# Moving the second layer norm of a fused attention and expert block from VectorE to ScalarE

## The chip, the core and the metric

The kernel runs on one core of a Trainium2 chip. The metric is the device time of one execution in microseconds (us), lower is better. The engines are named as in the profile: PE is TensorE (PEld is its weight load), DVE is VectorE, ACT is ScalarE, POOL is GpSimd, SP is SyncE. All sizes below are rows by columns, f32 unless said otherwise.

## The reference

A gated cross-attention block on 32 sequences of 64 tokens with 128 features, followed by a gated mixture of experts. The change touches only how the second `_layernorm` is applied.

```python
def _layernorm(x, axis=-1, eps=1e-05):
    m = jnp.mean(x, axis=axis, keepdims=True)
    v = jnp.var(x, axis=axis, keepdims=True)
    return (x - m) / jnp.sqrt(v + eps)

# attention: 16 heads of 8, softmax over 64 keys, output projection w_o
x = x + jnp.tanh(g_xattn[0]) * _L0_xattn_ref(_layernorm(x), ctx_1024, w_q, w_k, w_v, w_o)
# experts: logits = xf @ Wr + expert_bias, the top 2 of 8 by softmax, and a shared expert;
#   h = silu(gate) * up; out = sum_e rw * (h @ Wd) + silu(xf @ Sg) * (xf @ Su) @ Sd
x = x + jnp.tanh(g_ffn[0]) * _L0_ffn_ref(_layernorm(x), Wr, Wg, Wu, Wd, Sg, Su, Sd, expert_bias)
```

## The kernel before

The 2048 token rows are cut into 16 tiles of 128 rows (two sequences each). The kernel is one software pipeline written out by hand: for every engine a function `step(s, k)` lists what that engine does in step `s`, and `run_steps` calls it for all steps. Each engine works through its list in order. Different tiles are at different stages in one step: with tile `s` in the attention scores, tile `s + 1` is being projected, tile `s - 1` goes through the second half of attention, tile `s - 2` through the second norm, the gate and up projections and the router, and tile `s - 3` through the down projection. In the first steps and in the last ones a part of the stages is empty. Below, step n is the one in which tile n has its scores, so tile 0 has its second norm applied in step 2 and tile 15 in step 17.

What one step does around the second norm:

- At the end of the step ahead, DVE has written the first residual (`first_residual`, L491) and the mean and variance of each row (`second_stats`, `second_mean`, L498 and L504; the tile `mv` of the profile is `mv1` or `mv2`). POOL makes the inverse root from it in two operations (`second_inverse_root`: `ve` L386, `rstd` L390).
- DVE applies the norm, `x2ln = (x - mean) * rstd` (`second_norm`, L508), as the first thing of its step, ahead of the second residual of an older tile (L549) and of the maximum over the scores (`row_max`, L467).
- PE transposes `x2ln` into PSUM (`second_norm_transposed`, L665). On PE this stands behind the scores (L620) and the projections of the next tile (L604 to L608), and ahead of the denominators and the weighted values of tile `s - 1` (L642, L653).
- ACT rounds the transposed tile to `x2h` (`copy_second_norm`, L309), the first thing of its step; ahead of it in ACT's list stand the four copies of the values (`vx`, L289) of the step before, behind it the keys (`kT`, L278). DVE takes the rest, `x2l` (L513), behind `row_max` in its list. PE then runs the gate and up projections in three passes each (L669 to L671), first 384 columns (f = 0), later 256 columns (f = 1). The up projection with f = 1 waits for `hu` of f = 0 (DVE, L544).
- DVE goes on behind `x2l` with the two shifts (L474), `rden` (L481), `oT`, the router's logits, `sg` (L535), `top` and `hu` (L544).
- POOL goes on behind `rstd` with the router of tile `s - 3` (`top_p` L406, `top_atf` L410, `pick` L415), the inverse root of the first norm, the router's weights `rw` (L423), the weighing of the hidden products `hw` (L222, twice) and the masked keys `km` (L396). PE transposes `hw` (L692), ACT copies it (`hT`, L321), and PE does the down projection (L702).

Of the kernel before, what the change touches and what calls it, by code (L numbers as in the profile page):

```python
# [30 lines left out]
ALU = mybir.AluOpType  # L31
ACT = mybir.ActivationFunctionType
AX = mybir.AxisListType

P = 128
# [24 lines left out]
def block_kernel(nc, x, ctx_x, consts_a, consts_b, w_ffn, out):  # L60
# [5 lines left out]
    with ExitStack() as stack:  # L66
        def sbuf(name, shape, dt=F32):
            return stack.enter_context(nc.sbuf_tensor(name, shape, dt))

        def sem(name):  # L70
            return stack.enter_context(nc.semaphore(name))
# [10 lines left out]
        pows = sbuf("pows", [P, 4])  # L82
# [6 lines left out]
        bias = cb[:, B_BIAS:B_BIAS + EXPERTS]  # L89
        wo = cb[:, B_O:B_O + P]  # L90

        x_all = sbuf("x_all", [P, n_tiles, P])
# [15 lines left out]
        mv2 = sbuf("mv2", [P, 2])  # L108
        ve2 = sbuf("ve2", [P, 1])
        rstd2 = sbuf("rstd2", [P, 1])  # L110
        x2ln = sbuf("x2ln", [P, P])
        x2h = sbuf("x2h", [P, P], F32R)
        x2l = sbuf("x2l", [P, P], F32R)
# [36 lines left out]
        tanh_done, gates_ready = sem("tanh_done"), sem("gates_ready")  # L150
# [9 lines left out]
        rden_done, pv_ready = sem("rden_done"), sem("pv_ready")  # L160
        oT_ready, y1_ready, x1_done = sem("oT_ready"), sem("y1_ready"), sem("x1_done")
        st2_done, mv2_ready, ve2_done, rstd2_ready = sem("st2_done"), sem("mv2_ready"), sem("ve2_done"), sem("rstd2_ready")
        x2ln_ready, x2T_ready, x2h_ready, x2l_ready = sem("x2ln_ready"), sem("x2T_ready"), sem("x2h_ready"), sem("x2l_ready")
        g_ready = [sem("g_ready0"), sem("g_ready1")]
        u_ready = [sem("u_ready0"), sem("u_ready1")]
# [20 lines left out]
        def exists(t):  # L186
            return 0 <= t <= last

        def tile_of(array, t):
            return array[:, bass.ds(t, 1), :].rearrange("p o d -> p (o d)")  # L190

        def in_register(t):
            return not isinstance(t, int)
# [63 lines left out]
        def _(act):  # L257
# [45 lines left out]
            def copy_probs(t, k, c):  # L303
                act.wait_ge(pT_ready[c], t + 1)
                act.copy(pT[:, 4 * c:4 * c + 4, :], s_banks[c].rearrange("p (c t) -> p c t", t=P)).then_inc(pT_copied[c], 1)  # L305

            def copy_second_norm(t, k):
                act.wait_ge(x2T_ready, t + 1)
                act.copy(x2h[:], X2T).then_inc(x2h_ready, 1)  # L309
# [13 lines left out]

            def step(s, k):
                if exists(k - 2):
                    copy_second_norm(s - 2, k - 2)
                if exists(k + 1):
                    copy_keys(s + 1, k + 1)
                if k == -1:
                    copy_queries(0, 0)  # L330
                    gate_factors()
                if exists(k):
                    exponentials(s, k, 0)
                if exists(k - 2):
                    tanh(s - 2, k - 2, 0)
                if exists(k):
                    exponentials(s, k, 1)
                if exists(k + 1) and k >= 0:
                    copy_queries(s + 1, k + 1)
                if k in (0, 1):  # L340
                    round_weights(k)
                if exists(k):
                    copy_probs(s, k, 0)
                if exists(k - 3):
                    copy_products(s - 3, k - 3, 0)
                if exists(k - 2):
                    top_ratio(s - 2, k - 2)
                if exists(k - 3):
                    copy_products(s - 3, k - 3, 1)
                if exists(k):  # L350
                    copy_probs(s, k, 1)
                if exists(k - 2):
                    tanh(s - 2, k - 2, 1)
                if exists(k + 1):
                    copy_values(s + 1, k + 1)

            run_steps(act, step)

        @block.gpsimd
        def _(pool):  # L360
# [18 lines left out]
                inverse_root(t, mv1, ve1[:], rstd1[:, bass.ds(t, 1)], mv1_ready, ve1_done, rstd1_ready)  # L379

            def second_inverse_root(t):
                inverse_root(t, mv2, ve2[:], rstd2[:], mv2_ready, ve2_done, rstd2_ready)

            def inverse_root(t, mv, ve, rstd, mv_ready, ve_done, rstd_ready):
                pool.wait_ge(mv_ready, t + 1)
                pool.tensor_tensor(ve, mv[:, 1:2], pows[:, 2:3], ALU.add).then_inc(ve_done, 1)  # L386
                if in_register(t):
                    pool.wait_ge(pows_ready, 1)
                pool.wait_ge(ve_done, t + 1)
                pool.tensor_tensor(rstd, ve, pows[:, 0:1], ALU.pow).then_inc(rstd_ready, 1)  # L390
# [55 lines left out]
        def _(dve):  # L446
# [51 lines left out]
                dve.bn_stats(st2[:], tile_of(x_all, t)).then_inc(st2_done, 1)  # L498

            def second_mean(t, k):  # L500
                if in_register(t):
                    dve.wait_ge(gates_ready, 1)
                dve.wait_ge(st2_done, t + 1)
                dve.bn_aggr(mv2[:], st2[:]).then_inc(mv2_ready, 1)  # L504

            def second_norm(t, k):
                dve.wait_ge(rstd2_ready, t + 1)
                dve.tensor_scalar(x2ln[:], tile_of(x_all, t), mv2[:, 0:1], rstd2[:, 0:1], ALU.subtract, ALU.mult) \  # L508
                   .then_inc(x2ln_ready, 1)

            def second_norm_rest(t, k):
                dve.wait_ge(x2h_ready, t + 1)
# [37 lines left out]
                                         ALU.mult, ALU.add).then_inc(out_ready, 1)  # L550

            def step(s, k):
                if exists(k - 2):
                    second_norm(s - 2, k - 2)
                if exists(k - 4):
                    second_residual(s - 4, k - 4)
                if exists(k):
# [246 lines left out]
```

## Time and profile before

| what | value |
|---|---|
| time, median of 3 runs | 148.95 us (148.46 to 149.34) |
| the profiled execution's own time | 148.23 us |
| its span in the profile | 146.5 us |
| PE busy, share of the span | 135.1 us, 92% |
| DVE busy | 119.5 us, 82% |
| POOL busy | 97.8 us, 67% |
| ACT busy | 86.2 us, 59% |
| TensorE clock granted | 1.00 of full speed |

The profile is of one execution. What lies around its span (148.23 less 146.5) is 1.73 us of start and end that no engine's work fills. PE's busy time is modelled and includes waits between pipelined matmuls, so that 92% isn't PE at its peak. PE, DVE and ACT records of neighbours on one engine overlap by some hundredths of a microsecond: an instruction's end is its start plus its duration.

### The profile page before, as it was taken

The numbers are of one execution on the slowest core, as the hardware profiler recorded it, in microseconds if no ns is written. First come the engines' busy times: TensorE is split into PE (matmuls) and PEld (weight loads), VectorE is DVE, ScalarE is ACT, GpSimd is POOL, SyncE is SP. The second block draws the span as 40 slices with busy tenths as digits, with TensorE's granted clock in tenths as the row PEclk, the third lists the DMA queues.
The fourth block names the chain that finished last, engine by engine and source line by source line (L and its number), as shares of the span: only waits on it lengthen the run. The fifth ranks groups of instructions, "written<-read, shape, count | busy, mean of one in ns | idle before, by whom it ended". The sixth has DMA issues, their size and how long they took to land.

```text
span 146.5 us, 4722 instructions
## 1 busy us (share of the span) xinstructions
PE 135.1 (92%) x1800; PEld 115.7 (79%) x1800; DVE 119.5 (82%) x338; ACT 86.2 (59%) x262; POOL 97.8 (67%) x235
## 2 busy tenths in 40 slices
PE   7939899999999999999999999999999999997953
PEld 7929697679797979798989797988888887885733
DVE  4036478999999999999999999999999989977520
ACT  2316584939393939494857575766757584633510
POOL 1062756297969696969696877878695956467670
DMA  5981011010101010010101020201000000000000
GB/s 137 278 359 45 4 36 39 2 40 4 56 4 44 10 40 18 22 36 21 37 24 37 3 57 0 60 0 58 0 18 7 18 0 22 0 22 0 18 18 18
DMA packets 5493, 5.91 MB, mean 40 GB/s; under 512 B 608, under 2 KB 4832, under 8 KB 5472
## 3 DMA queue, kind: packets, MB, share of 16 engines
q1 hardware_dynamic: 4896, 4.31, 9.7%
q10 hardware_dynamic: 576, 1.31, 2.8%
q8 instruction: 14, 0.23, 0.7%
q14 instruction: 7, 0.06, 0.1%
HBM read 4.57 MB, written 1.05 MB: 38 GB/s over the span
## 4 chain that ended last, share of the span: by engine, by line
ACT 39%; DVE 39%; issue 6%; POOL 5%; PE 5%; DMA 4%; ACTq 0%; DVEq 0%; POOLq 0%
ACT probs L301 14%; DVE row_max L467 13%; ACT pT L305 9%; DVE probs L474 7%; ACT hT L321 6%; ACT th L313 6%; DVE sg L535 5%; DMA x_all<-x 4%; DVE x2ln L508 3%; DVE x_all L549 2%; DVE x2l L513 2%; ACT e L317 2%; DVE hu L544 2%; DVE mv L463 2%; ACT qT L281 1%
## 5 line engine op out<-in xcount | busy, mean ns | idle before, releaser
L301 ACT ACTIVATE probs<-probs,rstd 128x512 f32<-128x512 f32 x32 | 22.8, 720 | 14.6 <-DVE probs L474 14.6
L467 DVE TENSOR_REDUCE row_max<-ps_s 128x16 f32<-128x1024 f32 x16 | 19.5, 1219 | 5.4 <-PE ps_s L620 5.4
L222 POOL TENSOR_TENSOR hw<-hu,rw 128x384 f32<-128x384 f32 (+1 forms) x32 | 22.5, 725 | 1.3
L702 PE MATMUL ps_o<-we,hT 128*128 128x128 f32 x160 | 20.5, 275 | 0.2 <-ACT hT L321 0.2
L474 DVE TENSOR_TENSOR probs<-ps_s,row_max 128x512 f32<-128x512 f32 x32 | 20.5, 682 | 0.1
L628 PE MATMUL ps_s<-cb,probs 128*128 128x128 f32 x128 | 19.9, 278 | 0.1
L390 POOL TENSOR_TENSOR rstd<-ve,pows 128x1 f32<-128x1 f32 x32 | 17.9, 559 | 2.5
L702 PEld LDWEIGHTS ps_o<-we,hT 128*128 128x128 f32 x160 | 19.2, 191 | 0.4 <-issue 0.4
L305 ACT COPY pT<-ps_s 128x512 f32<-128x512 f32 x32 | 19.2, 604 | 0.3 <-PE ps_s L628 0.2
L309 ACT CAST x2h<-ps_g 128x128 fp32r<-128x128 f32 x16 | 4.3, 267 | 25.0 <-PE ps_g L665 25.0
L396 POOL TENSOR_TENSOR km<-kT,ca 128x512 f32<-128x512 f32 x16 | 16.7, 1042 | 2.6 <-ACT kT L278 2.6
L400 POOL TENSOR_TENSOR den<-e,pows 128x1 f32<-128x1 f32 x16 | 3.1, 192 | 22.6 <-ACT e L317 22.6
L544 DVE TENSOR_TENSOR hu<-sg,ps_u 128x384 f32<-128x384 f32 (+1 forms) x32 | 15.6, 488 | 2.1
L535 DVE SCALAR_TENSOR_TENSOR sg<-th,ps_g 128x384 f32<-128x384 f32 (+1 forms) x32 | 15.4, 482 | 2.2 <-ACT th L313 0.6
L321 ACT COPY hT<-ps_s 128x384 f32<-128x384 f32 (+1 forms) x32 | 14.0, 437 | 4.2 <-PE ps_s L692 4.2
L628 PEld LDWEIGHTS ps_s<-cb,probs 128*128 128x128 f32 x128 | 14.2, 141 | 2.7 <-ACT probs L301 1.7
L313 ACT ACTIVATE th<-ps_g 128x384 f32<-128x384 f32 (+1 forms) x32 | 14.3, 448 | 2.8 <-PE ps_g L671 2.7
L481 DVE RECIPROCAL rden<-ps_o 128x128 f32<-128x128 f32 x16 | 15.2, 950 | 0.5 <-PE ps_o L653 0.5
L415 POOL TENSOR_SCALAR pick<-cb,top_atf,top_p 128x8 f32<-128x8 f32 x32 | 13.2, 418 | 1.7
L669 PE MATMUL ps_g<-we_lo,x2h 128*128 128x384 f32 (+1 forms) x32 | 13.0, 405 | 1.0 <-DVE x2l L513 0.9
L620 PE MATMUL ps_s<-km,qT 32*64 32x256 f32 x256 | 11.0, 399 | 3.1 <-POOL km L396 2.5
L289 ACT COPY vx<-ps_qkv 64x64 f32<-64x64 f32 x64 | 13.4, 209 | 0.6
(70 smaller groups left out, 318.7 us busy)
## 6 DMA issues: line engine op xcount, KB each, us to landing
ctx<-ctx_x SPq DMA_DIRECT2D x14, 128.0 KB, 2.2
out<-x_all SPq DMA_DIRECT2D x16, 64.0 KB, 1.5
x_all<-x ACTq DMA_DIRECT2D x1, 768.0 KB, 10.0
we<-w_ffn SPq DMA_DIRECT2D x1, 576.0 KB, 9.9
we<-w_ffn SPq DMA_DIRECT2D x1, 388.0 KB, 6.9
ca<-consts_a SPq DMA_DIRECT2D x1, 258.0 KB, 3.2
ctx<-ctx_x ACTq DMA_DIRECT2D x2, 128.0 KB, 5.5
x_all<-x ACTq DMA_DIRECT2D x1, 256.0 KB, 5.9
```

The source lines that it names most:

```text
L222: eng.tensor_tensor(hw[:, part[f]].rearrange("p (e f) -> p e f", f=FE), hu[:, part[f]].rearrange("p (e f) -> p e f", f=FE), rw[:, e0:e1].r ...
L301: act.activation(half, half, ACT.Exp, scale=rstd1[:, bass.ds(t, 1)]).then_inc(probs_ready[c], 1)
L305: act.copy(pT[:, 4 * c:4 * c + 4, :], s_banks[c].rearrange("p (c t) -> p c t", t=P)).then_inc(pT_copied[c], 1)
L313: act.activation(th[:, part[f]], ps_g[:, 0:width[f]], ACT.Tanh, scale=0.5).then_inc(th_ready[f], 1)
L321: act.copy(hT[:, chunks[f][0]:chunks[f][-1] + 1, :], hT_bank(f).rearrange("p (c t) -> p c t", t=P)).then_inc(hT_copied[f], 1)
L390: pool.tensor_tensor(rstd, ve, pows[:, 0:1], ALU.pow).then_inc(rstd_ready, 1)
L467: dve.tensor_reduce(row_max[:].rearrange("p (q h) -> p q h", h=4), ps_s[:, :, 0:4 * SEQ].rearrange("p q (h k) -> p q h k", k=SEQ), AX.X, A ...
L474: dve.tensor_tensor(probs[:, k % 2, heads, :].rearrange("p (q h) k -> p q h k", h=4), ps_s[:, 2 * c:2 * c + 2, 0:4 * SEQ].rearrange("p q ( ...
L535: dve.scalar_tensor_tensor(sg[:, part[f]], th[:, part[f]], 1.0, ps_g[:, 0:width[f]], ALU.add, ALU.mult).then_inc(sg_done[f], 1)
L544: dve.tensor_tensor(hu[:, part[f]], sg[:, part[f]], ps_u[:, 0:width[f]], ALU.mult) \
L628: mm = pe.transpose(s_banks[c][:, P * i:P * (i + 1)], probs[:, k % 2, h:h + 2, :].rearrange("p h k -> p (h k)"), ident)
L702: mm = pe.matmul(Y2, hT[:, c, :], we[:, E_D + P * c:E_D + P * (c + 1)], start=(c == 0), stop=(c == CHUNKS - 1))
```

## The change

`x2ln` is no longer made by DVE. It is rewritten as `x * rstd + shift` with `shift = -mean * rstd`, one value per row. POOL makes `shift2` right behind `rstd`, as one operation on 128 rows by 1 column with two per-row factors (`mv2[:, 0:1]` times `rstd2` times -1). ACT then applies both in one activation (`Identity`, with a per-row scale and a per-row bias), placed in its list ahead of the rounding to `x2h`. Two waits come with it: POOL waits for the `x2ln` of the tile before ahead of a new `rstd2`, and DVE waits for the `shift2` of the tile before ahead of a new `mv2`.

```diff
@@ ACT
+            def second_norm(t, k):
+                act.wait_ge(shift2_ready, t + 1)
+                act.activation(x2ln[:], tile_of(x_all, t), ACT.Identity, scale=rstd2[:, 0:1],
+                               bias=shift2[:, 0:1]).then_inc(x2ln_ready, 1)
+
...
             def step(s, k):
                 if exists(k - 2):
+                    second_norm(s - 2, k - 2)
                     copy_second_norm(s - 2, k - 2)
@@ POOL
             def second_inverse_root(t):
+                if t >= 1:
+                    pool.wait_ge(x2ln_ready, t)
                 inverse_root(t, mv2, ve2[:], rstd2[:], mv2_ready, ve2_done, rstd2_ready)
+                pool.wait_ge(rstd2_ready, t + 1)
+                pool.tensor_scalar(shift2[:], mv2[:, 0:1], rstd2[:], pows[:, 1:2], ALU.mult, ALU.mult) \
+                    .then_inc(shift2_ready, 1)
@@ DVE
             def second_mean(t, k):
-                if in_register(t):
-                    dve.wait_ge(gates_ready, 1)
+                if k >= 1:
+                    dve.wait_ge(shift2_ready, t)
                 dve.wait_ge(st2_done, t + 1)
                 dve.bn_aggr(mv2[:], st2[:]).then_inc(mv2_ready, 1)
-
-            def second_norm(t, k):
-                dve.wait_ge(rstd2_ready, t + 1)
-                dve.tensor_scalar(x2ln[:], tile_of(x_all, t), mv2[:, 0:1], rstd2[:, 0:1], ALU.subtract, ALU.mult) \
-                   .then_inc(x2ln_ready, 1)
...
             def step(s, k):
-                if exists(k - 2):
-                    second_norm(s - 2, k - 2)
                 if exists(k - 4):
                     second_residual(s - 4, k - 4)
```

How the lists of the engines change, in a full step. A row is the line, the operation, what it writes and reads, and in brackets the semaphores that it waits for; the kernel after has its own line numbers.

ACT before, from the last copy of the attention probabilities of one step into the next step:

```order
L305 COPY pT<-ps_s 128x512 [waits pT_ready1]
L313 ACTIVATE th<-ps_g 128x256 [waits g_ready1]
L289 COPY vx<-ps_qkv 64x8x8 [waits pv_ready]
L289 COPY vx<-ps_qkv 64x8x8 x3
L309 CAST x2h<-ps_g 128x128 [waits x2T_ready]
L278 COPY kT<-ps_qkv 128x128 [waits qkv_ready]
L301 ACTIVATE probs<-probs,rstd 128x512 [waits shifted0,rstd1_ready]
```

ACT after, the same place:

```order
L307 COPY pT<-ps_s 128x512 [waits pT_ready1]
L320 ACTIVATE th<-ps_g 128x256 [waits g_ready1]
L291 COPY vx<-ps_qkv 64x8x8 [waits pv_ready]
L291 COPY vx<-ps_qkv 64x8x8 x3
L311 ACTIVATE x2ln<-x_all,shift,rstd 128x128 [waits shift2_ready]
L316 CAST x2h<-ps_g 128x128 [waits x2T_ready]
L280 COPY kT<-ps_qkv 128x128 [waits qkv_ready]
L303 ACTIVATE probs<-probs,rstd 128x512 [waits shifted0,rstd1_ready]
```

One activation has come in between the copies of the values and `x2h`; nothing else has moved on ACT. The number of table loads stays at one.

POOL before, around the inverse root of the second norm:

```order
L400 TENSOR_TENSOR den<-e,pows 128x1 [waits e21_ready]
L402 TENSOR_TENSOR top_p<-den,pows 128x1 [waits den2_done]
L386 TENSOR_TENSOR ve<-mv,pows 128x1 [waits mv2_ready]
L390 TENSOR_TENSOR rstd<-ve,pows 128x1 [waits ve2_done]
L406 TENSOR_TENSOR top_p<-e,top_p 128x1 [waits p1_done]
L410 CAST top_atf<-top_at 128x8 [waits top_ready]
```

POOL after:

```order
L413 TENSOR_TENSOR den<-e,pows 128x1 [waits e21_ready]
L415 TENSOR_TENSOR top_p<-den,pows 128x1 [waits den2_done]
L399 TENSOR_TENSOR ve<-mv,pows 128x1 [waits mv2_ready,x2ln_ready]
L403 TENSOR_TENSOR rstd<-ve,pows 128x1 [waits ve2_done]
L394 TENSOR_SCALAR shift<-mv,rstd,pows 128x1 [waits rstd2_ready]
L419 TENSOR_TENSOR top_p<-e,top_p 128x1 [waits p1_done]
L423 CAST top_atf<-top_at 128x8 [waits top_ready]
```

One operation has come in, and all of the router's work and the weighing stand behind it. On DVE the row of L508 is gone from between the mean of the first norm (L463) and the second residual (L549). The order of PE's and SP's lists is the same.

## Rows read from the trace of the kernel before

**Rows 1.** Busy time of each engine in one full step (instructions in brackets).

```profile
83.03:90.61 7.58, 7.58 (x110) 6.55 (x109) 7.26 (x22) 5.08 (x16) 5.87 (x15) 1.00 0.11 29
```

The columns are PE, PEld, DVE, ACT and POOL, then the granted clock, the DMA share and GB/s.

**Rows 2.** The chain that ended last, one piece: start, length, what.

```profile
82.78 0.23 DVE x2ln L508
```

**Rows 3.** Timeline of one full step: start, duration, engine, line, operation.

```profile
80.08 0.56 DVE L544 TENSOR_TENSOR hu<-sg,ps_u 128x384 f32<-128x384 f32 x1
...
80.69 0.39 PE L669 MATMUL ps_u<-we_lo,x2h 128*128 128x256 f32 x1
...
81.81 0.55 POOL L390 TENSOR_TENSOR rstd<-ve,pows 128x1 f32<-128x1 f32 x1
...
83.19 1.21 DVE L467 TENSOR_REDUCE row_max<-ps_s 128x16 f32<-128x1024 f32 x1
...
83.63 0.15 PEld L665 LDWEIGHTS ps_g<-cb,x2ln 128*128 128x128 f32 x1
...
84.05 0.27 ACT L309 CAST x2h<-ps_g 128x128 fp32r<-128x128 f32 x1 [1.62 <-PE ps_g L665]
...
84.34 0.29 DVE L513 TENSOR_TENSOR x2l<-ps_g,x2h 128x128 fp32r<-128x128 f32 x1
```

**Rows 4.** Timeline of the same step, POOL's weighing and PE's transposes of it.

```profile
84.64 1.41 POOL L222 TENSOR_TENSOR hw<-hu,rw 128x384 f32<-128x384 f32 x2
...
86.60 0.71 PE L692 MATMUL ps_s<-cb,hw 128*128 128x128 f32 x5
```

**Rows 5.** Timeline of step 2, where tile 0 is normed.

```profile
22.26 0.56 POOL L390 TENSOR_TENSOR rstd<-ve,pows 128x1 f32<-128x1 f32 x1
...
22.85 0.35 DVE L508 TENSOR_SCALAR x2ln<-x_all,mv,rstd 128x128 f32<-128x128 f32 x1 [0.48 <-POOL rstd L390]
...
23.50 0.14 PEld L665 LDWEIGHTS ps_g<-cb,x2ln 128*128 128x128 f32 x1
...
23.92 0.27 ACT L309 CAST x2h<-ps_g 128x128 fp32r<-128x128 f32 x1 [1.20 <-PE ps_g L665]
...
24.24 0.28 DVE L513 TENSOR_TENSOR x2l<-ps_g,x2h 128x128 fp32r<-128x128 f32 x1
```

**Rows 6.** Timeline of step 3, where tile 1 is normed.

```profile
29.19 0.55 POOL L390 TENSOR_TENSOR rstd<-ve,pows 128x1 f32<-128x1 f32 x1
...
30.32 0.14 PEld L665 LDWEIGHTS ps_g<-cb,x2ln 128*128 128x128 f32 x1
...
31.25 0.28 DVE L513 TENSOR_TENSOR x2l<-ps_g,x2h 128x128 fp32r<-128x128 f32 x1
```

**Rows 7.** Timeline of step 16, where tile 14 is normed.

```profile
127.25 0.55 POOL L390 TENSOR_TENSOR rstd<-ve,pows 128x1 f32<-128x1 f32 x1
...
127.91 0.34 DVE L508 TENSOR_SCALAR x2ln<-x_all,mv,rstd 128x128 f32<-128x128 f32 x1
```

**Rows 8.** Timeline of step 17, where tile 15 is normed.

```profile
133.52 0.55 POOL L390 TENSOR_TENSOR rstd<-ve,pows 128x1 f32<-128x1 f32 x1
...
134.10 0.35 DVE L508 TENSOR_SCALAR x2ln<-x_all,mv,rstd 128x128 f32<-128x128 f32 x1
...
134.56 0.14 PEld L665 LDWEIGHTS ps_g<-cb,x2ln 128*128 128x128 f32 x1 [0.61 <-issue]
...
134.93 0.27 ACT L309 CAST x2h<-ps_g 128x128 fp32r<-128x128 f32 x1 [2.13 <-PE ps_g L665]
```

**Rows 9.** The chain at the end: a handover on POOL and the two picks.

```profile
139.37 0.10 issue
139.46 0.80 POOL pick L415 x2
```

**Rows 10.** Groups of instructions by shape: count, busy us, mean ns, idle before.

```profile
L400 POOL TENSOR_TENSOR den<-e,pows 128x1 f32<-128x1 f32 x16 | 3.1, 192 | 22.6 <-ACT e L317 22.6
...
L317 ACT ACTIVATE e<-top 128x1 f32<-128x1 f32 x16 | 5.0, 315 | 0.0
...
L270 ACT ACTIVATE g_half<-g_tanh 128x1 f32<-128x1 f32 x1 | 0.2, 203 | 0.0
```

More of the change, by code:

```diff
@@ L110, in block_kernel @@
         rstd2 = sbuf("rstd2", [P, 1])
+        shift2 = sbuf("shift2", [P, 1])
         x2ln = sbuf("x2ln", [P, P])
@@ L162, in block_kernel @@
         st2_done, mv2_ready, ve2_done, rstd2_ready = sem("st2_done"), sem("mv2_ready"), sem("ve2_done"), sem("rstd2_ready")
+        shift2_ready = sem("shift2_ready")
         x2ln_ready, x2T_ready, x2h_ready, x2l_ready = sem("x2ln_ready"), sem("x2T_ready"), sem("x2h_ready"), sem("x2l_ready")
```

## The prediction, made before the changed kernel ran

> **What bounds the kernel now.** I read four views. The busy time by windows gives the size of a step: full steps repeat every 7.58 us, DVE is busy for 7.26 of them, ACT for 5.08 and POOL for 5.87 [rows 1]. DVE looks like the bound, and the chain that ended last does run through `x2ln` on DVE in every full step, for 0.23 us each time [rows 2]. Read alone, that promises a gain from taking it off DVE.
>
> The timeline of one step says otherwise, and I trust it more. The reader should look at what `x2l` waited for. Ahead of it on DVE stands `row_max`, which ends at 83.19 + 1.21 = 84.40. From ACT it needs `x2h`, which ends at 84.05 + 0.27 = 84.32, and `x2l` starts at 84.34 [rows 3]. So the two releasers are almost level, and the gap of 0.02 behind `x2h` is that of a handover: where DVE certainly sat waiting for another engine, the gap is 22.82 to 22.85, 0.03 [rows 5]. The chain view picked one of the two, `row_max`. The other is a ring of its own: `x2l`, then DVE's work down to `hu` (ends 80.08 + 0.56 = 80.64), then PE's up projection, which starts 0.05 later at 80.69, then on PE without a break the down projection, the scores and the projections, the weights of `x2ln` at 83.63, `x2h` at 84.05 and the next `x2l` at 84.34 [rows 3]. The ring closes in 7.58 us, and `x2ln` on DVE isn't in it: PE takes `x2ln` only when its own list has come to it.
>
> In four places `x2ln` does decide. In step 2, DVE stood idle for 0.48 us for `rstd` and made `x2ln` at 22.85 [rows 5]. In step 3 there is little room ahead of PE's 30.32 [rows 6]. In steps 16 and 17 no projections are left ahead of the transpose: `x2ln` ends at 134.10 + 0.35 = 134.45 and PE loads it at 134.56 [rows 8], and step 16 has the same shape [rows 7].
>
> **The change part by part.**
>
> *Removed:* 0.23 us of DVE in each step [rows 2]. In a full step it lets `row_max` start a little earlier, but `x2l` still waits for `x2h`. I count nothing. What hides it is PE's run from 80.69 to 83.63; were `row_max` really the releaser, it would be worth up to 0.23 a step (a rival below).
>
> *Added,* one after the other, from the end of `rstd` on POOL to the end of `x2ln`:
> - the handover on POOL ahead of an operation with two per-row factors, 0.10, and the operation itself. The nearest row is `pick`, two in 0.80 us, so 0.40 [rows 9]; it has 8 columns and `shift2` has one, so I take 0.39. From below: an addition of 128 rows by 1 costs 0.192 [rows 10].
> - the handover to ACT, 0.03 [rows 5].
> - the activation on 128 x 128 with two per-row operands. `x2h`, without any, takes 0.27 [rows 3]. One per-row operand costs 0.315 - 0.203 = 0.11 [rows 10], two 0.22, so 0.49. From below: 0.27, if they cost nothing.
>
> R = 0.10 + 0.39 + 0.03 + 0.49 = 1.01, with rounding 1.02. I compute with 1.02. The lower bound is 0.10 + 0.19 + 0.03 + 0.27 = 0.59. Before, the same distance was 0.38 in step 17 (134.07 to 134.45) [rows 8] and 0.45 in step 16 (127.80 to 128.25) [rows 7].
>
> The Trainium skill (VectorE: DVE Perf Modes, section on the TRN2 errata) puts a ScalarE operation from SBUF to SBUF at 224 cycles plus one per element at 1.2 GHz, 0.29 us for 128. By it R would be 0.82 and the total below 1.0 us in place of 1.8. The sum doesn't use it; I keep to the rows.
>
> *A full step:* `rstd` ends at 82.36 [rows 3], so `x2ln` would end at 83.38. PE needs about 0.11 from its end to the weights (134.45 to 134.56 [rows 8]), so 83.49, against 83.63. Hidden, with 0.14 to spare. On ACT the waiting activation stands in a gap of 1.62 us [rows 3], and behind it only `x2h` and `kT`, which wait for PE anyway. On POOL the whole router and `hw` move back by about 0.5. `hw` ends at 86.05, and PE's transposes start at 86.60 [rows 4]; the last two of the five come later still, so that is hidden too, barely. POOL itself has 7.58 - 5.87 = 1.7 us of idle time a step. The new wait of POOL for the `x2ln` of the tile before, and of DVE for `shift2`, are over by about 7 us when they are asked. Full steps: 0.
>
> *Step 2* (tile 0, no second wait on PE, so 0.05 as behind `hu` [rows 3]): `rstd` ends at 22.82, `x2ln` at 23.84, weights at 23.89. With PE idle ahead of it, `x2h` starts 0.37 later (134.56 to 134.93 [rows 8]), 24.26, ends 24.53, and `x2l` starts at 24.55 against 24.24 [rows 5]: **+0.31**. `row_max` being early doesn't help, `x2l` being behind it.
>
> *Step 3:* everything on DVE down to `mv2` follows `x2l` back to back, so `rstd` ends at 29.74 + 0.31 = 30.05, `x2ln` at 31.07, weights at 31.18 (30.32 before), `x2h` ends at 31.82 and `x2l` starts at 31.84 against 31.25 [rows 6]: +0.59 in all, that is **+0.28** more. From there the ring above carries the delay on: it has no slack to absorb it.
>
> *Step 16:* 1.02 - 0.45 = **+0.57**. Behind the transpose on PE stand the denominators and weighted values of the last tile, for which DVE waits. *Step 17:* 1.02 - 0.38 = **+0.64**; here each engine waits for the one ahead. In step 15 the delay of `x2ln` ends in a wait for `probs` that is there now; I count 0.
>
> Sum: 0.31 + 0.28 + 0.57 + 0.64 = **+1.80 us**, or in general 4 R - 2.28. On the profiled execution's own 148.23 that gives 150.03; this execution ran 0.72 below the median of the three timed runs, so for the median I add to 148.95 and forecast **150.7 us**.
>
> **The rivals.**
>
> *A, faster:* `row_max` and not `x2h` releases `x2l`, and DVE sets the pace. Then each of the 11 full steps gives back 0.23: 1.80 - 2.53 = -0.73, 148.2 us. For it: the chain view [rows 2] and DVE's 7.26 of 7.58 [rows 1]. The Trainium skill (Perfetto Trace Analysis, section Identifying the Most-Contended Engine) says to optimize the engine with the highest occupancy first, which speaks for this rival. Against it: the 0.02 between `x2h` and `x2l`. It decides from the point where `x2h` would come more than 0.2 ahead of `x2l`; it comes 0.02 ahead. Chance 0.06.
>
> *B, much slower:* R is above 1.15, and PE waits for `x2ln` in each full step as well. With R = 1.30 the four places cost 4 x 1.30 - 2.28 = 2.92, and 11 steps 0.15 each 1.65: +4.6, 153.5 us. For it: only 0.14 of room, and `hw` on POOL is as near. Against it: it takes a third more than the pick on POOL, or more than 0.6 on ACT. Chance 0.09.
>
> *C, no change:* both new operations are near their lower bounds. With R = 0.59 steps 2 and 3 cost nothing, steps 16 and 17 cost 0.14 and 0.21: +0.35, 149.3 us; step 3 may even win back some 0.2, since `x2l` there was held by DVE's list (`x2h` was over at 30.32 + 0.42 + 0.27 = 31.01, `x2l` began at 31.25 [rows 5, 6]): +0.1, 149.1 us. It holds up to R = 0.75 (+0.7). Chance 0.13.
>
> **How the numbers follow.** The forecast, R between 0.75 and 1.15, has the chance 0.72 and spans +0.7 to +2.3: 149.7 to 151.3 us. 0.5% of 148.95 is 0.74 us, about what a measurement of this kernel can tell from no change, as its runs spread from 148.46 to 149.34. Slower by more than that are the forecast and B, 0.81; within it C, 0.13; faster A, 0.06. The range takes in C down to 149.1 and adds 0.4 to the forecast's upper end for the spread of the runs: 149.1 to 151.7. It leaves out A and most of B.
>
> **What would show it.** In the profile after: a full step still takes 7.58 us, and in it `x2l` starts 0.02 to 0.03 behind the end of `x2h`, with DVE idle for a moment ahead of `row_max` or of `x2l`; `shift2` takes about 0.39 and `x2ln` on ACT about 0.49; `x2ln` ends more than 0.11 ahead of PE's weight load in full steps and directly ahead of it in steps 2, 3, 16 and 17, where PE's idle time is put down to ACT. The start of `x2l` of tile 2 is 0.6 later than before, and that of tile 13 too. I am wrong if the period has changed, in either direction, or if the first two tiles don't set the pipeline back, because something in step 3 has slack that I took for none.

## The result, and the profile after

The changed kernel takes 152.0 us (median; 150.92 to 152.08), against 149.04 (148.46 to 149.34) for the kernel before beside it: a ratio of 1.018, with a 95% interval of 1.0125 to 1.023. One execution of 157.73 us, at a mean clock of 0.85, is left out of the comparison. Timed again later, the same kernel gave 1.0165 (1.012 to 1.021). So the change makes the kernel slower by 1.2 to 2.3%, or 1.9 to 3.4 us. The forecast was 150.7, in a range up to 151.7. On the 148.95 us that it was made for, the ratio of 1.018 gives 151.6, just inside the range; the median of 152.0 itself lies 0.3 above it. The side was right and the size too small.

The profiled execution of the changed kernel took 150.92 us, with a span of 149.1 against 146.5. The first view is the busy time of each engine in windows, first in a full step, then near the end. The columns are the window, its length, PE, PEld, DVE, ACT and POOL, the granted clock, the DMA share and GB/s.

```profile
83.03:90.61 7.58, 7.58 (x114) 6.55 (x113) 7.19 (x21) 5.56 (x18) 6.18 (x16) 1.00 0.11 29
136.00:139.00 3.00, 1.72 (x8) 1.47 (x9) 0.29 (x1) 1.21 (x3) 2.59 (x7) 0.94 0.08 22
139.00:142.00 3.00, 3.00 (x16) 2.88 (x15) 2.01 (x8) 1.32 (x4) 1.30 (x5) 0.50 0.00 0
```

Against [rows 1], ACT has gained 0.48 us in a step and POOL 0.31, and DVE has lost 0.07. The window has the length of one full step in both kernels. The last row holds what the forecast didn't have: from 139 to 142 us the granted clock is 0.50, which is the 1.2 GHz level, where the profile before shows 1.00 throughout:

```profile
136.00:139.00 3.00, 2.85 (x19) 2.22 (x18) 1.65 (x7) 1.91 (x5) 1.84 (x4) 1.00 0.00 0
139.00:142.00 3.00, 1.52 (x13) 1.20 (x11) 0.95 (x3) 0.00 (x0) 2.63 (x7) 1.00 0.08 22
```

The timeline of the same full step as in [rows 3], in the changed kernel (start, duration, engine, line, operation):

```profile
82.57 0.55 POOL L403 TENSOR_TENSOR rstd<-ve,pows 128x1 f32<-128x1 f32 x1
83.22 0.34 POOL L394 TENSOR_SCALAR shift<-mv,rstd,pows 128x1 f32<-128x1 f32 x1
83.34 0.32 DVE L557 SCALAR_TENSOR_TENSOR x_all<-ps_o,g_half,x_all 128x128 f32<-128x128 f32 x1
83.59 0.49 ACT L311 ACTIVATE x2ln<-x_all,shift,rstd 128x128 f32<-128x128 f32 x1 [0.53 <-POOL shift L394]
83.79 1.23 DVE L480 TENSOR_REDUCE row_max<-ps_s 128x16 f32<-128x1024 f32 x1
84.27 0.14 PEld L671 LDWEIGHTS ps_g<-cb,x2ln 128*128 128x128 f32 x1
...
84.69 0.27 ACT L316 CAST x2h<-ps_g 128x128 fp32r<-128x128 f32 x1 [0.60 <-PE ps_g L671]
84.99 0.29 DVE L521 TENSOR_TENSOR x2l<-ps_g,x2h 128x128 fp32r<-128x128 f32 x1
```

The chain that ended last, in the same step, at PE's scores:

```profile
83.06 0.62 PE ps_s L626 x16
```

`x2h` ends at 84.69 + 0.27 = 84.96 and `x2l` starts 0.03 later, as the ring wants it. DVE's work ahead of `row_max` ends at 83.34 + 0.32 = 83.66, and `row_max` starts at 83.79: DVE now waits there for the scores, which end at 83.06 + 0.62 = 83.68. `row_max` starts 1.20 ahead of `x2l`, where it started 1.15 ahead before [rows 3], so nearly all that the edit took off DVE has turned into waiting. It ends at 83.79 + 1.23 = 85.02, as close to the start of `x2l` as `x2h` does; which of the two holds it is decided by the experiments, not by this view. `x2ln` ends at 83.59 + 0.49 = 84.08, 0.19 ahead of PE's weights.

Step 17 in the changed kernel, beside [rows 8]:

```profile
134.34 0.18 DVE L517 BATCH_NORM_AGGREGATE mv<-st 128x2 f32<-128x6 f32 x1
...
134.67 0.19 POOL L399 TENSOR_TENSOR ve<-mv,pows 128x1 f32<-128x1 f32 x1 [0.36 <-DVE mv L517]
...
135.96 0.49 ACT L311 ACTIVATE x2ln<-x_all,shift,rstd 128x128 f32<-128x128 f32 x1 [1.88 <-POOL shift L394]
136.60 0.30 PE L671 MATMUL ps_g<-cb,x2ln 128*128 128x128 f32 x1 [1.16 <-ACT x2ln L311]
137.23 0.29 DVE L521 TENSOR_TENSOR x2l<-ps_g,x2h 128x128 fp32r<-128x128 f32 x1 [1.41 <-ACT x2h L316]
```

PE, ACT and DVE each stand idle for more than a microsecond, one waiting for the next.

To see where 2.6 us of span come from I took the start of `x2l` of each tile from both traces and subtracted:

| place | before | after | later by | added here | forecast |
|---|---|---|---|---|---|
| tile 0, step 2 | 24.24 | 24.51 | 0.27 | 0.27 | 0.31 |
| tile 1, step 3 | 31.25 | 31.90 | 0.65 | 0.38 | 0.28 |
| tile 13, step 15 | 122.24 | 122.86 | 0.63 | 0 | 0 |
| tile 14, step 16 | 129.03 | 130.31 | 1.28 | 0.65 | 0.57 |
| tile 15, step 17 | 135.23 | 137.23 | 2.00 | 0.72 | 0.64 |
| end of the span | 146.5 | 149.1 | 2.6 | 0.6 | 0 |

`rstd` of tile 0 ends at 22.81 us before and at 22.82 after, so its 0.27 come in behind that. From tile 1 to tile 13 nothing is added in twelve steps. The four places of the forecast give 2.0 us in place of 1.8, and behind tile 15 another 0.6 comes in, where the clock is low: from `x2l` of tile 15 to the end it is 11.83 us in place of 11.22.

### The profile page after: what moved, and what is told of

Same layout as the page of the kernel before. It is cut to its first block, busy times and chain, and to the rows that moved or that the text cites. A ratio compares the mean times of both kernels' runs of the same rounds, so it can differ in the third digit from the quotient of the medians.

```text
span 149.1 us, 4768 instructions
## 1 busy us (share of the span) xinstructions
PE 136.2 (91%) x1800; PEld 117.2 (79%) x1800; DVE 118.1 (79%) x322; ACT 93.7 (63%) x278; POOL 102.6 (69%) x251
## 4 chain that ended last, share of the span: by engine, by line
PE 69%; DVE 11%; POOL 7%; DMA 4%; ACT 4%; issue 3%; ACTq 0%; POOLq 0%
PE ps_o L708 10%; PE ps_s L634 8%; PE ps_s L626 6%; PE ps_s L698 5%; PE ps_o L648 5%; PE ps_g L675 4%; DMA x_all<-x 4%; PE ps_u L675 4%; PE ps_o L659 4%; PE ps_qkv L610 3%; PE ps_u L677 3%; PE ps_u L676 3%; PE ps_g L676 2%; PE ps_g L677 2%; DVE probs L487 2%
## 5 line engine op out<-in xcount | busy, mean ns | idle before, releaser
L708 PEld LDWEIGHTS ps_o<-we,hT 128*128 128x128 f32 x160 | 19.7, 195 | 0.4 <-issue 0.4
L311 ACT ACTIVATE x2ln<-x_all,shift,rstd 128x128 f32<-128x128 f32 x16 | 7.9, 492 | 11.0 <-POOL shift L394 11.0
L428 POOL TENSOR_SCALAR pick<-cb,top_atf,top_p 128x8 f32<-128x8 f32 x32 | 12.5, 399 | 1.7
```

Source lines behind the costliest of these rows:

```text
L708: mm = pe.matmul(Y2, hT[:, c, :], we[:, E_D + P * c:E_D + P * (c + 1)], start=(c == 0), stop=(c == CHUNKS - 1))
```

## Experiments

My theory was a ring through PE and ACT that sets the full step, with a slack of one or two tenths for `x2ln`, and a price of 4R - 2.28 at the ends, R being the time from the end of `rstd` to the end of `x2ln`. Rival 1: DVE is the bound, and its gain was eaten by something else. Rival 2: the loss is spread, or comes from the clock or from the added waits.

### Change only the full steps, or only the ends

`x2ln` is made by ACT (with `shift2` on POOL) for some tiles, and by DVE for the others. POOL's new wait stays for every tile behind tile 0, and DVE's from the first shift on. The cut shows ACT's part beside the changed kernel and DVE's beside the kernel before.

```diff
+        on_act = lambda t: 2 <= t <= 13          # first kernel
+        on_act = lambda t: not 2 <= t <= 13      # second kernel
...
@@ ACT
+                if exists(k - 2) and on_act(k - 2):
+                    second_norm(s - 2, k - 2)
@@ DVE
-                if exists(k - 2):
+                if exists(k - 2) and not on_act(k - 2):
                     second_norm(s - 2, k - 2)
```

> Tiles 0, 1, 14 and 15 are normed on DVE as before, tiles 2 to 13 on ACT as after. Ring theory (a full step is set by the ring DVE hu, PE, ACT x2h, DVE x2l, and only the four places at the ends cost time): as fast as the kernel before, within 0.3 us of it, with full steps of 7.58 us. DVE theory (DVE sets the pace, the change gains in full steps and loses more at the ends): 2.5 us faster than before, full steps of 7.35 us. Theory that ACT and POOL cost time in full steps too: slower than before by 1 us or more.

> The reverse: tiles 0, 1, 14 and 15 on ACT with shift2 from POOL as after, tiles 2 to 13 on DVE as before. Ring theory: the whole loss of the changed kernel, x2l of tile 15 about 2.0 us later than before, time 2.6 us above before. DVE theory: slower than the changed kernel by 2.5 us, so 5 us above before. Theory that the loss lies in the full steps: no slower than before.

The first, changed in the full steps alone, took 148.69 us, a ratio of 0.997 (0.993 to 1.002): no difference. The second, changed at tiles 0, 1, 14 and 15 alone, took 152.01, a ratio of 1.023 (1.016 to 1.031), like the whole change. So the loss sits in the four places, and in the full steps the edit neither costs nor gives. In the first kernel tile 15 is normed by DVE with both new waits in place, and its `x2l` comes 0.14 later behind that of tile 14 than before (6.333 against 6.196). The timeline of the first kernel, `x2h` of one full step, its `x2l` and the next:

```profile
46.03 0.27 ACT L321 CAST x2h<-ps_g 128x128 fp32r<-128x128 f32 x1 [0.60 <-PE ps_g L685]
...
46.33 0.29 DVE L533 TENSOR_TENSOR x2l<-ps_g,x2h 128x128 fp32r<-128x128 f32 x1
...
53.91 0.29 DVE L533 TENSOR_TENSOR x2l<-ps_g,x2h 128x128 fp32r<-128x128 f32 x1
```

The period is 7.58, and `x2h` ends at 46.30, 0.03 ahead of `x2l`. The second kernel's trace has one blemish: one full step of 7.94 in place of 7.58, in which 0.36 is lost in a way that the profile doesn't explain. (Three of the kernels below have one such step too, of 7.66, 7.66 and 7.82.) In the same trace the clock is low at 12 to 14 us, near the start and not near the end:

```profile
12.00:14.00 2.00, 2.00 (x11) 2.00 (x11) 1.51 (x4) 1.37 (x3) 0.94 (x1) 0.50 0.21 66
```

This settles what the 0.6 us behind tile 15 are. In this trace, and in those of two kernels below that also have ACT's `x2ln` at the ends and the low stretch near the start (two shifts; no added waits), the way from `x2l` of tile 15 to the end is 11.22 us, as in the kernel before. In both traces of the changed kernel, with the low stretch at 139 us, it is 11.83 and 11.94. What the clock takes at the end it takes near the start instead: `x2l` of tile 0 stands at 25.5 to 25.9 us in those three traces and at 24.5 in the changed kernel's.

### Less and more work on DVE

The strongest test of rival 1 is to take the 0.23 us off DVE without adding anything anywhere, and then to add them once more.

```diff
@@ no x2ln for tiles 2 to 13: PE transposes what tile 1 left
-                if exists(k - 2):
+                if exists(k - 2) and made(k - 2):        # made: not 2 <= t <= 13
                     second_norm(s - 2, k - 2)
...
-                pe.wait_ge(x2ln_ready, t + 1)
+                pe.wait_ge(x2ln_ready, sum(1 for i in range(t + 1) if made(i)))
@@ the other kernel: x2ln twice, the first one into a tile that nobody reads
                 dve.wait_ge(rstd2_ready, t + 1)
+                if 2 <= t <= 13:
+                    dve.tensor_scalar(x2more[:], tile_of(x_all, t), mv2[:, 0:1], rstd2[:, 0:1], ALU.subtract, ALU.mult)
```

> The kernel before, with x2ln left out for tiles 2 to 13 (PE transposes the x2ln of tile 1 again and waits for nothing; the output of these tiles is not the reference's). DVE is relieved and nothing is put in its place: the most that moving x2ln away could gain in full steps. Ring theory: 0 to 0.3 us faster than before, full steps still 7.56 to 7.58 us, x2l starts 0.02 to 0.03 behind the end of x2h. DVE theory: 2.5 us faster, full steps 7.35 us.

> The kernel before, with x2ln made twice on DVE for tiles 2 to 13 (the first one into a tile that nobody reads). DVE gets 0.23 us more per full step. Ring theory: row_max and x2h are level to 0.03 us before, so now row_max releases x2l and the step grows by about 0.20, to 7.78 us: 2.2 to 2.5 us slower. If DVE had real slack in full steps: no change. Together with the run that leaves x2ln out it brackets the slack of DVE from both sides.

Without `x2ln` the kernel took 148.8 us, a ratio of 0.998 (0.993 to 1.003). Had rival 1 held, twelve tiles at 0.23 would have given 2.8 us (2.5 by the eleven steps that the forecast counted). The timeline of it, one step and the next `x2l`:

```profile
45.96 0.27 ACT L312 CAST x2h<-ps_g 128x128 fp32r<-128x128 f32 x1 [1.63 <-PE ps_g L668]
...
46.26 0.29 DVE L516 TENSOR_TENSOR x2l<-ps_g,x2h 128x128 fp32r<-128x128 f32 x1
...
53.84 0.29 DVE L516 TENSOR_TENSOR x2l<-ps_g,x2h 128x128 fp32r<-128x128 f32 x1
```

46.26 to 53.84 is 7.58: nothing gained, and `x2l` stands 0.03 behind `x2h` (45.96 + 0.27 = 46.23). With `x2ln` twice it took 152.2, a ratio of 1.024 (1.017 to 1.031), and the timeline shows a longer step:

```profile
45.78 1.21 DVE L468 TENSOR_REDUCE row_max<-ps_s 128x16 f32<-128x1024 f32 x1
46.91 0.28 DVE L516 TENSOR_TENSOR x2l<-ps_g,x2h 128x128 fp32r<-128x128 f32 x1
...
54.71 0.28 DVE L516 TENSOR_TENSOR x2l<-ps_g,x2h 128x128 fp32r<-128x128 f32 x1
```

Here the step is 7.80, 0.21 longer, and `x2l` starts as `row_max` ends (neighbours on DVE overlap by some hundredths). So DVE's list and the one through PE and ACT are level: of the 0.23 us added to DVE 0.21 are paid, and the 0.23 taken from it give nothing. The chain view, which names one of two releasers, can't show that.

### Is PE's place for the transpose the next limit?

In this kernel too `x2ln` isn't made for tiles 2 to 13; PE's transpose of these tiles moves ahead of the projections, so that `x2h` comes early.

```diff
                 if exists(k):
                     scores(s, k)
+                if exists(k - 2) and not made(k - 2):
+                    second_norm_transposed(s - 2, k - 2)
                 if exists(k + 1):
                     projections(s + 1, k + 1)
...
-                if exists(k - 2):
+                if exists(k - 2) and made(k - 2):
                     second_norm_transposed(s - 2, k - 2)
```

> As the run that leaves x2ln out for tiles 2 to 13, and PE transposes x2ln ahead of the projections for these tiles, not behind them (the output of these tiles is not the reference's). x2h comes 0.7 us earlier and can no longer hold x2l. Ring theory: the next thing in the ring is the scores, for which row_max waits; they were 0.04 us off, so full steps become 7.54 us, 0.3 to 0.5 us faster than before. Theory that x2h alone held DVE back: full steps of 7.35 us, 2.5 us faster.

The timeline of one full step, and the next `x2l`:

```profile
44.32 0.42 PE L623 MATMUL ps_s<-km,qT 32*64 32x256 f32 x8
44.39 0.32 DVE L552 SCALAR_TENSOR_TENSOR x_all<-ps_o,g_half,x_all 128x128 f32<-128x128 f32 x1
...
44.84 1.23 DVE L470 TENSOR_REDUCE row_max<-ps_s 128x16 f32<-128x1024 f32 x1
...
45.03 0.27 ACT L312 CAST x2h<-ps_g 128x128 fp32r<-128x128 f32 x1 [0.92 <-PE ps_g L668]
...
45.99 0.28 DVE L516 TENSOR_TENSOR x2l<-ps_g,x2h 128x128 fp32r<-128x128 f32 x1
...
53.51 0.28 DVE L516 TENSOR_TENSOR x2l<-ps_g,x2h 128x128 fp32r<-128x128 f32 x1
```

`x2h` now ends 0.69 ahead of `x2l`, and the step is 7.52, 0.07 shorter and no more. DVE is free at 44.39 + 0.32 = 44.71, PE's scores end at 44.32 + 0.42 = 44.74 and `row_max` starts at 44.84: the next limit is again PE's list, by way of the scores. The ratio is 0.996 (0.991 to 1.002), so even this kernel, which leaves the norm out, can't be told from the kernel before. That `x2h` comes early gains only these 0.07 us a step: two ways lead from PE to `x2l`, by `x2h` and by the scores and `row_max`, and they differ by no more. In full steps there was next to nothing for the change to win.

### How much room x2ln has in a full step

The changed kernel, with the shift made twice, one after the other.

```diff
@@ POOL, beside the changed kernel
                 pool.wait_ge(rstd2_ready, t + 1)
+                pool.tensor_scalar(shift_first[:], mv2[:, 0:1], rstd2[:], pows[:, 1:2], ALU.mult, ALU.mult) \
+                    .then_inc(first_done, 1)
+                pool.wait_ge(first_done, t + 1)
                 pool.tensor_scalar(shift2[:], mv2[:, 0:1], rstd2[:], pows[:, 1:2], ALU.mult, ALU.mult) \
                     .then_inc(shift2_ready, 1)
```

> The changed kernel with shift2 made twice in a row on POOL (the first into a tile that nobody reads): the way from rstd to x2ln grows by 0.34 + 0.10 = 0.44 us. Ring theory: in full steps of the changed kernel x2ln ends 0.19 ahead of the weight load, of which the handover takes 0.11, so 0.07 is absorbed and each of 11 full steps grows by 0.37 to 7.95 us; the four places cost 0.44 each: 4.1 + 1.8, about 5.8 us above the changed kernel. Theory that the way has much slack in full steps: 1.8 us above it.

It took 156.9 us (two executions, 156.8 and 156.97), a ratio of 1.057 (1.055 to 1.059). The timeline of one full step, POOL first, then ACT, PE and DVE, and the next `x2l`:

```profile
47.45 0.34 POOL L396 TENSOR_SCALAR shift_first<-mv,rstd,pows 128x1 f32<-128x1 f32 x1
47.89 0.34 POOL L399 TENSOR_SCALAR shift<-mv,rstd,pows 128x1 f32<-128x1 f32 x1
...
48.26 0.49 ACT L313 ACTIVATE x2ln<-x_all,shift,rstd 128x128 f32<-128x128 f32 x1 [0.97 <-POOL shift L399]
...
48.39 0.39 PE L619 MATMUL ps_qkv<-ctx,wq 128*128 128x128 f32 x2
48.90 0.30 PE L676 MATMUL ps_g<-cb,x2ln 128*128 128x128 f32 x1
...
49.24 0.27 ACT L318 CAST x2h<-ps_g 128x128 fp32r<-128x128 f32 x1 [0.48 <-PE ps_g L676]
...
49.53 0.29 DVE L526 TENSOR_TENSOR x2l<-ps_g,x2h 128x128 fp32r<-128x128 f32 x1 [0.28 <-ACT x2h L318]
...
57.43 0.29 DVE L526 TENSOR_TENSOR x2l<-ps_g,x2h 128x128 fp32r<-128x128 f32 x1 [0.29 <-ACT x2h L318]
```

The second shift adds 47.89 - 47.45 = 0.44 to R, and the step grows from 7.585 to 7.90, by 0.315. So the room was 0.44 - 0.315 = 0.12 us. I had expected less, with steps of 7.95 and a loss of 5.8 us against the changed kernel's 152.0; it was 4.9. The lines of the changed kernel agree with the room: from the end of `x2ln` to `x2l` it is 0.91 us in its full step (84.08 to 84.99) and 0.78 in step 17 (136.45 to 137.23), where nothing is to spare. This is rival B's mechanism: `x2ln` holds PE up (PE's projections end at 48.39 + 0.39 = 48.78 and the transpose starts at 48.90, and ACT and DVE wait for it), and it would begin at R = 0.97 + 0.12, about 1.1.

### The two new waits

At three of the four places the time between two `x2l` held about 0.13 us that R doesn't explain, so I took both waits out of the changed kernel. They are not needed for the order: each is implied by a longer way round through the other engines.

```diff
@@ POOL
-                if t >= 1:
-                    pool.wait_ge(x2ln_ready, t)
@@ DVE
-                if k >= 1:
-                    dve.wait_ge(shift2_ready, t)
```

> The changed kernel without the two waits that came with it: POOL no longer waits for x2ln of the tile before ahead of rstd2, DVE no longer for shift2 of the tile before ahead of mv2 (DVE's x2l of the tile before, which is ahead in its list, already follows both). In the trace of the changed kernel these two made mv2 later by 0.05 us and ve by another 0.07 to 0.08 in steps 3, 16 and 17. Wait theory: 0.12 to 0.14 us come back in each of the three places, x2l of tile 15 starts 1.6 us later than before instead of 2.0, full steps stay at 7.58 us, and time falls by 0.4 us against the changed kernel at the same granted clock. Theory that waits that are long over cost nothing, and the shortfall of the prediction lies in the durations of shift2 and x2ln: no change.

The changed kernel itself ran once more beside it:

> The changed kernel once more, to have executions at every granted clock. Of 30 executions of the kernel before, 11 had a mean granted clock of 0.998 to 1.000 and a span of 146.4 to 146.7, 7 had 0.986 to 0.988 and 146.5 to 147.8, 12 had 0.972 to 0.977 and 148.0 to 148.6; of 5 of the changed kernel none was above 0.989. Theory that the dips come by themselves, whatever the kernel: some executions of the changed kernel reach 1.000 too, with a span 2.0 us above before, 148.6; and at each clock level the difference to before is 2.0 us. Theory that PE's waits at the ends of the changed kernel cause the dips: none above 0.99 again, and the loss stays near 2.7 us.

| time between two `x2l` | changed (first profile) | without the waits | difference |
|---|---|---|---|
| tile 0 to tile 1 | 7.388 | 7.251 | 0.137 |
| tile 13 to tile 14 | 7.447 | 7.312 | 0.135 |
| tile 14 to tile 15 | 6.923 | 6.790 | 0.133 |
| full step (mean) | 7.585 | 7.584 | 0 |

That is 0.41 us in all, and with the second profile of the changed kernel 0.40. Where it is lost shows in the timeline of step 16. In the changed kernel, the index search and the mean of the second norm on DVE, and `ve` on POOL:

```profile
127.29 0.16 DVE L539 FIND_INDEX8 top_at<-top,logits 128x8 uint32<-128x8 f32 x1
127.42 0.18 DVE L517 BATCH_NORM_AGGREGATE mv<-st 128x2 f32<-128x6 f32 x1
...
127.74 0.19 POOL L399 TENSOR_TENSOR ve<-mv,pows 128x1 f32<-128x1 f32 x1 [0.23 <-DVE mv L517]
```

and without the waits:

```profile
128.37 0.16 DVE L535 FIND_INDEX8 top_at<-top,logits 128x8 uint32<-128x8 f32 x1
128.45 0.16 DVE L513 BATCH_NORM_AGGREGATE mv<-st 128x2 f32<-128x6 f32 x1
128.69 0.19 POOL L397 TENSOR_TENSOR ve<-mv,pows 128x1 f32<-128x1 f32 x1
```

From the start of the index search to that of `ve` it is 0.45 with the waits and 0.32 without: 0.05 ahead of `mv`, 0.02 in its duration, 0.06 between its end and `ve`. All fifteen tiles that have the two waits show the same three differences, and POOL's 0.06 is missing where DVE alone has its wait (the kernel of the next section). In neither case does the wait hold anything up by its condition, which had been met some microseconds before. The time comes and goes with the second wait; what the engine does in it the trace doesn't show. The kernel without the waits took 150.85 us (1.0115; 1.0077 to 1.0152), the changed one beside it 151.61 (1.0165; 1.012 to 1.021). The 0.76 between the medians is more than 0.41; some of the rest is that all ten executions without the waits had a mean clock of 0.987 to 0.989, and three of the eight others 0.977. Of the executions at 0.985 to 0.989 alone the median spans are 149.1 and 149.7. The profiled span is no shorter, 149.3 against 149.1: its low stretch lies near the start, where it takes more than at the end.

### POOL's part and DVE's wait alone

The kernel before, with `shift2` made on POOL although nobody reads it, and DVE's wait for it.

```diff
@@ POOL, beside the kernel before
                 inverse_root(t, mv2, ve2[:], rstd2[:], mv2_ready, ve2_done, rstd2_ready)
+                pool.wait_ge(rstd2_ready, t + 1)
+                pool.tensor_scalar(shift2[:], mv2[:, 0:1], rstd2[:], pows[:, 1:2], ALU.mult, ALU.mult) \
+                    .then_inc(shift2_ready, 1)
@@ DVE
-                if in_register(t):
-                    dve.wait_ge(gates_ready, 1)
+                if k >= 1:
+                    dve.wait_ge(shift2_ready, t)
```

> The kernel before, with shift2 made on POOL for every tile and read by nobody; x2ln stays on DVE. It measures what the added POOL operation costs by standing ahead of the router and the weighing. Ring theory: nothing, within 0.3 us of before, full steps 7.58 us. Rival (the delay of hw reaches PE): 0.1 or more in each step, over 1 us slower.

It took 149.43 us, a ratio of 1.0085 (1.0055 to 1.0115), where I had expected no difference beyond 0.3 us. Its full steps are 7.58, so in them the router and the weighing, pushed back on POOL, are indeed hidden. The profiled span is 147.6, 1.0 above the usual 146.6 at full clock, and it is 147.6 to 147.7 in all three executions at that clock, so the loss repeats. Against the profile before (146.5) it loses 0.15 ahead of `x2l` of tile 0, 0.09 in step 3, 0.41 between tiles 1 and 2, 0.23 between tiles 11 and 12, 0.08 in step 17 and 0.26 behind `x2l` of tile 15. The 0.15 says little, as the other kernels with DVE's `x2ln` for tile 0 have its `x2l` at 23.95 to 24.32 us. The 0.09 and 0.08 fit the wait; step 16 shows none of it, as `x2ln` stood there behind `hu` on DVE and not directly behind `rstd`. The 0.26 comes in at the end, where `hT` follows `x2l` of tile 15 0.38 later than before: there POOL's pushed-back work does reach the end, as long as `x2l` itself is on time. The largest piece is this, on DVE behind the `x2l` of tile 1:

```profile
34.15 0.54 DVE L540 SCALAR_TENSOR_TENSOR sg<-th,ps_g 128x384 f32<-128x384 f32 x1
34.61 0.16 DVE L530 MAX8 top<-logits 128x8 f32<-128x8 f32 x1
35.20 0.56 DVE L549 TENSOR_TENSOR hu<-sg,ps_u 128x384 f32<-128x384 f32 x1 [0.43 <-issue]
```

DVE stands for 0.43 us ahead of `hu`, and "issue" says that nothing it waits for is seen to come late: PE had finished the up projection of f = 0 before. It isn't there in the steps behind. It has nearly the size of the stall in the step of 7.94 above. Its cause stays open.

### Keeping PE busy in step 17

If the 0.6 us behind tile 15 come from the low clock, and the clock fell because PE was half idle in 136 to 139 us (1.72 of 3.00 busy), extra matmuls there should win it back.

`keep_warm(n, bank)` issues `n` matmuls of zeros into a PSUM bank that nobody reads then.

```diff
@@ PE, beside the changed kernel
+                if k == last + 2:
+                    keep_warm(5, s_banks[0])
                 if exists(k - 2):
                     second_norm_transposed(s - 2, k - 2)
+                if k == last + 2:
+                    keep_warm(3, s_banks[0])
```

> The changed kernel with 5 matmuls of zeros on PE ahead of the transpose of x2ln of tile 15 and 3 behind it, into a PSUM bank that is free by then. In the profile of the changed kernel the granted clock fell to 0.50 from 139 to 142 us, behind PE's waits for this tile. Clock theory: with PE busy in these waits the clock stays at 1.00 to the end and 0.6 us come back. If the fall has another cause, or the matmuls are in the way of the transpose: no gain or up to 0.3 us slower.

It took 151.96 us, a ratio of 1.023 (1.018 to 1.028): nothing won. In its trace the clock holds at 1.00 up to 144 us, and then it falls all the same:

```profile
142.00:144.00 2.00, 0.53 (x5) 0.34 (x4) 0.39 (x2) 0.00 (x0) 1.77 (x5) 1.00 0.11 33
144.00:146.00 2.00, 1.78 (x11) 1.33 (x11) 0.00 (x0) 0.84 (x2) 0.37 (x1) 0.85 0.00 0
146.00:148.00 2.00, 1.23 (x6) 0.93 (x5) 0.35 (x1) 0.00 (x0) 0.00 (x0) 0.50 0.00 0
```

The low stretch moved from 139 to 142 to behind 144. As a remedy it failed (one of its four executions, at a mean clock of 0.997, still had a span of 149.1), and what puts the low stretch into nearly every execution of the changed kernel isn't settled.

## Why the prediction was right and where it was wrong

**What bounds a full step: right, and shown.** The ring through PE and ACT held: 7.585 us before and after, `x2l` 0.03 behind `x2h`, and 0.07 less once `x2h` was freed. The second way from PE to `x2l`, by the scores and `row_max`, is only these 0.07 us shorter, which the forecast did not say. Taking the work off DVE without any replacement gained nothing. Where the Trainium skill (Perfetto Trace Analysis, section Identifying the Most-Contended Engine) would have the engine with the highest occupancy optimized first, the runs don't bear it out here: DVE was busy for 7.26 of 7.58 us, and 0.23 us less of it in twelve steps gave a ratio of 0.998 (0.993 to 1.003).

**The new operations: nearly right.** The activation took 0.492 us against 0.49, the shift 0.34 against 0.39. R came out at 0.97 and not 1.02: in step 17 it is 0.105 + 0.340 + 0.035 + 0.492 for the handover on POOL, the shift, the handover to ACT and the activation. That the activation came out so exactly may be luck in part: its 0.27 was taken from `x2h`, which reads PSUM, while `x2ln` reads a tile in SBUF, and no run separates the two. The activation's group in the profile's page, with its count, busy time and mean in ns:

```profile
L311 ACT ACTIVATE x2ln<-x_all,shift,rstd 128x128 f32<-128x128 f32 x16 | 7.9, 492 | 11.0 <-POOL shift L394 11.0
```

The Trainium skill has two figures for it. That of the prediction (VectorE: DVE Perf Modes, section on the TRN2 errata), whose example is a copy, gave 0.29 us; with two per-row operands 0.492 were measured. The other (ScalarE: Activation LUTs, section What ACT_TABLE_LOAD costs) puts an activation at 186 ns plus 0.833 ns per element, and 93 ns more for each per-row operand. An estimate from it is 0.48 us for this one; the trace agrees, 0.492.

**The room in a full step: about right, in part by luck.** 0.14 us were forecast and 0.12 measured, by the kernel with two shifts. But the new waits, priced at nothing, took 0.11 of the room (from the end of `rstd` to `x2l` it is 1.87 us in the full step of the changed kernel, 83.12 to 84.99, against 1.98 before, 82.36 to 84.34), and the shorter shift gave only 0.05 back: the forecast had counted the room too small to begin with. The 0.5 us by which POOL's router is pushed back cost nothing in a full step.

**The four places: right in place, with one term priced at nothing.** With R = 0.97, 4R - 2.28 gives 1.60 us; measured are 2.00. The step of the forecast that failed is the sentence that the new wait of POOL for `x2ln` and that of DVE for `shift2` "are over by about 7 us when they are asked". So they are, and they still cost some 0.07 us each. In a full step the room covers it: the period is the same with and without them. In steps 3, 16 and 17, where the mean, the inverse root, the shift and the norm are one chain, it is 0.13 to 0.14 each, 0.41 in all, which is what is missing. Tile 0 has no such wait, and there the forecast was over by the 0.05 of the shift: 0.27 against 0.31. With both corrections the places read 0.26, 0.37, 0.65 and 0.72, against 0.27, 0.38, 0.65 and 0.72 measured.

**The clock: a term that the sum left at nothing.** The rest of the profile's 2.6 us, 0.6 of it, lies behind tile 15, at the 1.2 GHz level, and isn't there in the traces whose low stretch lies elsewhere. The same kind of matmul at either level, both in the changed kernel:

```profile
127.00 0.28 PE L676 MATMUL ps_u<-we_hi,x2h 128*128 128x256 f32 x1
```

```profile
140.18 0.42 PE L676 MATMUL ps_g<-we_hi,x2h 128*128 128x256 f32 x1
```

The forecast took one profile at clock 1.00 for the kernel. It was the best case and not the usual one. By the mean clock of each execution the spans fall into levels:

| mean clock | kernel before, 46 executions beside the experiments | changed kernel, 12 executions |
|---|---|---|
| 0.998 to 1.000 | 18, median span 146.6 | none |
| 0.985 to 0.989 | 11, median 147.4 | 8, median 149.7 |
| 0.966 to 0.977 | 17, median 148.2 | 4, median 149.9 |

Within a level the difference is 2.3 and 1.7 us, about the 2.0 of the four places. The remainder up to the 2.4 to 3.0 between the medians goes with the changed kernel never having had an execution above 0.989. Adding 1.80 to a median of executions at mixed clocks assumed that the mixture stays the same, and it didn't. That the idle time of PE at the ends brings this about is argued only: of 28 executions of kernels with ACT's `x2ln` at the ends and no extra matmuls none was at 0.99 or above, against 37 of 83 of the kernels with DVE's `x2ln` there, so the link with the change is plain. Its mechanism is not: the low stretch lies now at the start, now at the end, and the extra matmuls didn't remove it.

**The rivals.** A (faster) is excluded by the kernel without `x2ln`. B's mechanism is real but began to bite only with a second shift. C fails as both operations were far from their lower bounds. No version tried is faster than the kernel before by more than the measurement can tell: ACT's `x2ln` in full steps alone comes out level with it.

## What to carry to other kernels

Where two lists release the same instruction within some hundredths of a microsecond, relieving one gives nothing and loading either costs most of the load (0.21 of 0.23 us on DVE, 0.315 of 0.44 on the way through PE); look at both ends' times, not at the busy share or at the one that the chain names. Moving an operation to an idle engine was paid here where the pipeline fills and drains, since there the whole chain from statistics to use stands bare: price it there, handovers and each added wait included. And before a difference is added to a median, look at which clocks the executions behind that median had.

## What the hardware showed that I had not expected

- A second wait ahead of an instruction, on a semaphore raised long before, went with 0.07 us more on DVE (0.05 ahead of it, 0.02 in its duration) and 0.06 on POOL, ahead of two small operations.
- The same program has executions at three levels of the mean clock, with about 0.8 us of span between neighbours in the kernel before (146.6, 147.4, 148.2). In the traces with a low stretch it lies between 10 and 15 us in three kernels and behind 138 us in two.
- An activation with two per-row operands took 0.22 us longer than the rounding of an equally large tile, 0.492 against 0.27. The rounding reads PSUM and the activation SBUF, so that the 0.22 isn't shown to be the operands' alone.
- DVE can stand for 0.4 us ahead of an instruction with all that it needs seemingly there, in one step and not in those behind it. This stays open.
